# Delta stage of a graph and mixture network: two levels of a triangular inverse issued together on TensorE

## What was changed

The products `Zb` (step n) and `T` (step n - 1) become one entry of the list, `Zb and T`, in which the heads alternate between the two. `Z` and `U` move forward by about half a step against the state update, and `T` of a step is issued one step after its `Zb`. On VectorE most block columns come between `BA` of one step and `r` of the next; on ScalarE the low mask comes between `U copy` and `Zb copy`. The work of every engine stays the same, instruction for instruction.

```diff
-            MID, MAIN = 16.2, 17.2
+            MID, MAIN = 15.8, 17.2
...
-                return (("mask", -0.45), ("turn", -0.2), ("kq", -0.1), ("low mask", 0.08), ("gram", 0.21), ("decay", 0.25),
+                return (("mask", -0.45), ("turn", -0.35), ("kq", -0.25), ("low mask", 0.17), ("gram", 0.22), ("decay", 0.25),
                         ("exp", 0.35), ("weigh", 0.45), ("BA", 0.72))
...
-                for what, at in (*fronts(n), ("Z", MID + 0.005), ("Z copy", MID + 0.1), ("U", MID + 0.25), ("U copy", MID + 0.35),
-                                 ("Zb", MID + 0.5), ("Zb copy", MID + 0.6), ("T", MID + 0.75), ("T copy", MID + 0.85),
+                for what, at in (*fronts(n), ("Z", MID - 0.1), ("Z copy", MID), ("U", MID + 0.25), ("U copy", MID + 0.35),
+                                 ("Zb and T", MID + 0.41), ("Zb copy", MID + 0.45), ("T copy", MID + 1.46),
...
+            plan.append((NC + MID + 0.41, "Zb and T", NC))
...
-                    plan.append((first + int(at) + 0.4 + 0.78 * (at - int(at)), "block column", (q, k)))
+                    part = at - int(at)
+                    part = part + 0.5 if part < 0.18 else 0.76 + 0.66 * (part - 0.18)
+                    plan.append((first + int(at) + part, "block column", (q, k)))
...
+                    if what == "Zb and T":
+                        if n < NC:
+                            PE.wait_ge(*U_ready.at(n + 1))
+                        if n >= 1:
+                            PE.wait_ge(*Zb_ready.at(n))
+                        if n >= 2:
+                            PE.wait_ge(*T_ready.at(n - 1))
+                        for i in range(HG):
+                            if n < NC:
+                                t, g, hs, MA, MB = places(n)
+                                h = g * HG + i
+                                a = PE.matmul(bank[3][64:128, 256 + 64 * i:320 + 64 * i], BA[0:64, t % R, h, 0, 64:128],
+                                              Lf[0:64, t % 2, h, :], start=True, stop=True)
+                                if i == HG - 1:
+                                    a.then_inc(*Zb_done.up())
+                            if n >= 1:
+                                t, g, hs, MA, MB = places(n - 1)
+                                h = g * HG + i
+                                a = PE.matmul(bank[3][0:64, 256 + 64 * i:320 + 64 * i], Zb[64:128, (n - 1) % 2, i, :],
+                                              U[64:128, t % 2, h, 64:128], start=True, stop=True)
+                                if i == HG - 1:
+                                    a.then_inc(*T_done.up())
...
                     if what == "Z":
...
-                            PE.wait_ge(*T_ready.at(n))
+                            PE.wait_ge(*Z_ready.at(n))
...
                     if what == "U":
                         PE.wait_ge(*Z_ready.at(n + 1))
+                        if n >= 1:
+                            PE.wait_ge(*U_ready.at(n))
```

More of the change, by code:

```diff
@@ L2026, in tensor @@
                             a.then_inc(*gate_done.up())
-                    if what not in ("turn", "decay", "gram", "Z", "U", "Zb", "T", "through", "solve", "sums"):
+                    if what not in ("turn", "decay", "gram", "Z", "U", "Zb and T", "through", "solve", "sums"):
+                        continue
+                    if what == "Zb and T":
[20 more added lines that the diff above has]
+                                    a.then_inc(*T_done.up())
                         continue
@@ L2089, in tensor @@
                         a.then_inc(*U_done.up())
[L2090 to L2101, removed]
                     if what == "through":
```

## The program it belongs to

```python
def step(S, x):
    qt, kt, vt, bt, gt = x
    S = S * jnp.exp(gt)[..., None, None]
    kv = jnp.einsum('bhk,ebhkv->ebhv', kt, S)
    delta = (vt[None] - kv) * bt[..., None]
    S = S + kt[None, :, :, :, None] * delta[..., None, :]
    ot = jnp.einsum('bhk,ebhkv->ebhv', qt * scale, S)
    return (S, ot)
S0 = jnp.zeros((E, Bs, H, DK, DV), jnp.float32)
_, o = jax.lax.scan(step, S0, xs)
```

## The kernel as it stood

| what | us |
|---|---|
| median of 3 runs (3234.3 to 3257.41) | 3238.14 |
| the profiled execution | 3234.17 |
| span of that execution in the trace | 3232.3 |
| TensorE matmul busy | 2943.3 (91%) |
| VectorE busy | 1675.3 (52%) |
| ScalarE busy | 1127.2 (35%) |
| GpSimd busy | 1485.3 (46%) |

### One profiled run, no edit

The page is one execution under the profiler, slowest core; times in us unless marked ns, Lnnn a source line. Parts: engine busy times, 40 slices in busy tenths (PEclk is TensorE's granted clock), DMA queues, the critical chain, the costliest instruction groups (busy, mean ns, idle before and its releaser), DMA issues.

```text
span 3232.3 us, 46069 instructions
## 1 busy us (share of the span) xinstructions
PE 2943.3 (91%) x16081; PEld 1689.6 (52%) x16081; DVE 1675.3 (52%) x3820; ACT 1127.2 (35%) x2501; POOL 1485.3 (46%) x1471
## 2 busy tenths in 40 slices
PE   6999999988899899869999998999999999999828
PEld 3433566667677644447777764444533333444424
DVE  7633365578344432268777633442267777521361
ACT  3312422288122222435666431220044444331201
POOL 0565656488644537633333204544566666200004
PEclk9999999999999999979999998999999999999959
DMA  5400001120111234434454444211176666500404
GB/s 172 139 19 5 7 25 49 46 71 16 39 45 44 73 129 158 169 99 123 128 140 125 126 140 153 80 61 37 51 210 205 198 198 197 160 0 26 182 0 131
DMA packets 275961, 321.38 MB, mean 99 GB/s; under 512 B 155807, under 2 KB 193569, under 8 KB 275732
## 3 DMA queue, kind: packets, MB, share of 16 engines
q1 hardware_dynamic: 219684, 182.57, 18.6%
q0 software_dynamic: 51840, 134.60, 13.4%
q10 hardware_dynamic: 4208, 1.25, 0.2%
HBM read 215.75 MB, written 104.60 MB: 99 GB/s over the span
## 4 chain that ended last, share of the span: by engine, by line
PE 75%; issue 10%; DVE 6%; POOL 4%; ACT 3%; DMA 2%; SPq 0%; ACTq 0%; POOLq 0%; DVEq 0%
PE bank L2714 8%; PE bank L1522 5%; PE bank L2706 5%; PE bank L708 4%; PE bank L1117 4%; PE bank L1301 3%; PE bank L2377 3%; PE bank L2868 3%; PE bank L2861 3%; PE bank L439 3%; PE bank L731 2%; PE bank L762 2%; PE bank L2357 2%; PE bank L1311 2%; PE bank L858 2%
## 5 line engine op out<-in xcount | busy, mean ns | idle before, releaser
L2686 POOL DMA_INDIRECT conv_src<-xn_rows,keep x288 | 272.2, 945 | 176.4 <-DVE conv_msg L2752 111.1
L291 POOL DMA_INDIRECT sorted_bias<-perf_rec,place x256 | 259.1, 1012 | 145.6 <-PE bank L708 90.6
L2714 PE MATMUL bank<-conv_msg,conv_hot 128*128 128x512 f32 x576 | 273.0, 597 | 0.6 <-ACT conv_msg L2733 0.6
L2752 DVE TENSOR_TENSOR conv_msg<-bank,conv_src 128x512 f32<-128x512 f32 x288 | 185.6, 686 | 47.1 <-PE bank L2706 47.1
L1933 POOL TENSOR_TENSOR delta_dec<-delta_dec,rates_of 128x512 f32<-128x512 f32 x64 | 68.1, 1064 | 288.9 <-ACT delta_dec L1985 288.9
L666 POOL DMA_INDIRECT sorted_edge<-rec,place x128 | 126.8, 990 | 140.7 <-PE bank L1362 75.1
L2733 ACT ACTIVATE conv_msg<-conv_msg 128x1024 f32<-128x1024 f32 x144 | 152.0, 1055 | 102.1 <-DVE conv_msg L2752 102.1
L1117 PE MATMUL bank<-bias_prod,bias_hot 128*128 128x256 f32 x640 | 148.2, 387 | 25.3 <-ACT bias_hot L1070 12.8
L2706 PE MATMUL bank<-conv_we,conv_eT 64*128 64x512 f32 x576 | 164.6, 649 | 0.7 <-ACT conv_eT L2730 0.7
L1101 POOL TENSOR_TENSOR bias_prod<-bias_col,bias_rec 128x512 f32<-128x512 f32 x128 | 147.3, 1180 | 16.4 <-PE bank L1117 15.8
L1117 PEld LDWEIGHTS bank<-bias_prod,bias_hot 128*128 128x128 f32 x640 | 120.2, 192 | 53.8 <-issue 28.5
(11 more groups left out here) (502 smaller groups left out, 6646.3 us busy)
## 6 DMA issues: line engine op xcount, KB each, us to landing
keep<-slot_qkv SPq DMA_DIRECT2D x32, 512.0 KB, 4.0
delta_kv<-slot_qkv SPq DMA_DIRECT2D x32, 512.0 KB, 4.0
sorted_edge<-sort_pad SPq DMA_DIRECT2D x8, 1440.0 KB, 7.2
keep<-sorted_edge SPq DMA_DIRECT2D x18, 640.0 KB, 4.9
slot_out<-delta_o SPq DMA_DIRECT2D x64, 128.0 KB, 2.1
conv_src<-xn_rows,keep POOLq DMA_INDIRECT x288, 3.6
X<-in_x SPq DMA_DIRECT2D x4, 1024.0 KB, 11.2
sorted_bias<-perf_rec,place POOLq DMA_INDIRECT x256
```

Source lines behind the costliest of these rows:

```text
L291: POOL.indirect_dma_start(out=sorted_bias, out_offset=bass.IndirectOffsetOnAxis(ap=place[:, 0, c:c + 1], axis=0), in_=rec0[:, c, :], in_of ...
L2686: POOL.indirect_dma_start(out=src[:, n % 4, j, :], out_offset=None, in_=xn_rows, in_offset=bass.IndirectOffsetOnAxis(ap=rec[:, g % 3, k + ...
L2714: a = PE.matmul(bank[n % 2][:, :], hot[:, g % 2, k + j, :], msg[:, q, j, :], start=j == 0, stop=j == 1)
L2752: DVE.tensor_tensor(msg[:, q, j, :], bank[2 + 2 * q + j][:, :], src[:, n % 4, j, :], ALU.add).then_inc(*raw.up())
```

## On the chip

Run time went down by 0.88%.

The changed kernel takes 3208.93 us (median of 4 runs, 3201.97 to 3215.71) against 3238.95 us (4 runs, 3234.3 to 3257.41). The ratio is 0.9912, 95% interval 0.9888 to 0.9937: faster by 0.9%, about 30 us by the medians.

What follows compares the result with a forecast made beforehand. TensorE sets the steady pace, VectorE the steps with the largest columns. Some 14 us from six batches plus a few from the last sixteen steps made 17 us less: 3221 us, 3203 to 3240 us in 8 of 10 cases.

Steps and rivals of the forecast that it cites:

- six batches of eight steps: Steady part of the delta stage: eight steps fall from 65.5 to about 63 us, some 14 us over six batches.
- Both products in about 0.7 us, 0.65 us less per step: Zb and T on TensorE, using opposite array quarters: both in about 0.7 us; at most 42 us in 64 steps.
- The steps with large block columns: Steps where VectorE inverts blocks: those with the largest columns stay at VectorE's own 8 to 9 us, limiting the gain.
- The last sixteen steps a few more: Last sixteen steps, with gate products between: a few us more gain beside the some 14 us from six batches.
- The columns that moved behind the products of keys: On VectorE, moved columns stand ahead of r, for which solve waits, so part of the gain is lost; no separate size.
- The strongest way to lose: Blocks' copy and two transfers no longer fit before Z; with r late, eight batches each lose 4 us more: 3258 us.

## Looking back

### Why the prediction was right, and what it had wrong

**The main cause.** The kernel became faster because TensorE works on the two 64 x 64 products Zb and T at the same time. Together they take 0.69 us instead of 0.67 + 0.68 us, and a light step, one that only TensorE bounds, falls from 7.79 to 7.06 us. With all the rest of the change in place but the two products apart, such a step is 7.67 us, eight steps take 65.9 us as against 65.5 us before, and the kernel takes 3230.5 us, against 3208.9 us with the whole change and 3237.7 to 3242.5 us (medians of three series) before. By these medians the separation costs 22 of the 30 us. By the ratios to the kernel before (0.9956, interval 0.9929 to 0.9983, against 0.9912, interval 0.9888 to 0.9937) it costs 0.0044 or 14 us of 28 us. At like mean clocks (0.959 and 0.961 of full speed) it costs 15 to 21 us. Part of the rest is overlap as well: in the last sixteen steps no other product comes between the two in that run, and they overlapped there too (steps of 7.08 us, against 7.42 us before and 6.87 us with the whole change). The new order by itself gains nothing in the steady part.

**The forecast of 3221 us, in a range of 3203 to 3240 us, held the measured 3208.9 us; it was 12 us too slow.** It forecast 17 us, the medians moved by 30 us, the ratio's interval stands for some 20 to 36 us, and at a mean clock of 0.959 the two kernels differ by 21 to 25 us. The 17 us were a sum of about 14 us from six batches of eight steps and about 3 us from the last sixteen steps. By the runs the first term is too large and the second too small (both below), so part of the sum's nearness is luck.

**Both products in about 0.7 us, 0.65 us less per step: right.** Measured 0.69 us for both, and 0.73 us less per light step. Of these 0.73 us, 0.61 us go when the two products are put apart and 0.12 us belong to the rest of the order.

**The steps with large block columns, the pairs of operations with which VectorE inverts the blocks, stay where VectorE puts them, so that eight steps fall from 65.5 us to about 63 us only: right in kind, a little too much.** Undisturbed groups of eight took 62.9 to 64.2 us, though eight light steps would be 56.5 us. That is 1.9 us less in the mean, so six batches make 11.5 us instead of 14 us. TensorE's waits for VectorE before `solve`, the product with the inverse, grew from 7.7 to 20.7 us in 32 steps. With sixteen of the thirty columns left out they fell to 8.5 us, eight steps to about 60.2 us and the kernel to 3181 us. So these columns hold the steps for 3.4 us in eight, and 3.7 us above eight light steps remain; 2.1 us of those are again waits for VectorE, which still has fourteen columns.

**"The last sixteen steps a few more", about 3 us in the sum: mis-sized.** From step 48 to step 62 the trace shows 113.5 us instead of 122.8 us, 9.3 us. VectorE has the columns of one batch there, in the first six of these steps, and behind them the step beside the gate products went from 7.42 to 6.87 us; 0.55 us in each of fifteen steps would be 8.3 us. The lower clock was granted there for 14.5 us, in the kernel before for 17.0 us, so a small part of the 9.3 us may be the clock. The first eight steps, one of the six batches of the sum, gave 4.4 us in the traces (68.17 to 63.76 us), but 2.8 us of that lie in one step in which the clock stood at its lower level in the kernel before.

**The columns that moved behind the products of keys were named as a cost, since `r`, for which `solve` waits, stands behind them: not borne out, and perhaps of the wrong sign.** With the columns alone put back, the kernel took 3227.9 us, 19 us more by the medians, 8 us more by the ratios to the kernel before, whose intervals overlap, and 2 to 8 us more at like clocks. The waits before `solve` fell then by 0.6 us in eight steps (17.9 us in 31 steps, against 20.7 us in 32), so the cost that was named is there, but small, and the kernel was not faster without it. What the step left out is that VectorE's work is not equally long wherever it stands. In the trace a column operation of 228 elements took 1.12 us next to GpSimd's products and one of 220 elements 0.39 us behind BA. Of 240 such operations, 41 took over 0.48 us in the kernel before and 30 in the changed one; 0.41 us is what the largest takes undisturbed. That this is what makes the old places slower is argued and not shown, for with the new places and the two products apart only 19 of 239 took so long.

**The strongest way to lose, a trip of the blocks that no longer fits before Z, the first of the four products that join the blocks, with 4 us lost in each batch: a real wait, far smaller.** Z waits 2.5 us for the transfer of a block in 32 steps, nothing before; that is 0.6 us a batch. One of these waits, 1.61 us long, was followed by a fall of the clock, and that one batch took 67.79 us, 4.2 us more than the undisturbed ones. With the columns back at their old places Z's waits are 6.2 us in 31 steps. The 3258 us named for this case do not follow from its words: 4 us in each of eight batches above 3238 us would be 3270 us.

**What stays open.** How much of the loss with the columns back is the collision with GpSimd, how much Z's wait and how much the clock; and how much of the 30 us by the medians is owed to the runs' clocks, since only one run of the changed kernel has the same mean clock as runs of the kernel before.

### What to carry to other kernels

Two small products that use opposite quarters of TensorE's array were worth an alternating order here even though one of them had to wait for the next step of the pipeline; to have them next to each other already gave more than half of the time saved on the pair (0.39 of 0.66 us). Before such a gain is counted for every step, set the other engines' work in the same step beside it: here 5.8 us were to be had in eight steps (8 x 0.73 us) and 1.9 us were kept, the rest lost mostly to waits for VectorE (3.3 us). And see whether VectorE's operations on two operands stand beside GpSimd's: one of 228 elements took 1.12 us there and 0.40 us elsewhere, 2.8 times as long. What that is worth in the kernel's time these runs do not settle.

### What the runs showed of the hardware

**By its records TensorE started a product ahead of older ones in the opposite quarter.** With four Zb products and then four T products in the program, the records show T's first instructions at 1623.94 us, 1624.05 us and 1624.11 us, among the last Zb instructions (1623.99, 1624.05, 1624.11 us). The Trainium skill, page "TensorE: Matmul & The Clock Gate", section "Part 3: Packing small matmuls — row/col tiling", says that matmuls start and end strictly in program order. These records differ from it: T's first instruction starts 0.05 us ahead of the next Zb instruction and 0.17 us ahead of the last. The shorter step (7.34 us, against 7.67 us with the two apart) fits the records.

**The clock fell behind some of TensorE's waits.** In the changed kernel TensorE waited 2.0 us for VectorE before the `solve` at 1588.47 us; then this is the view by stretches of 4 us (busy time and instructions of PE, PEld, DVE, ACT and POOL, the granted clock, the share of the DMA engines, GB/s):

```profile
1584.00:1588.00 4.00, 2.47 (x29) 1.57 (x27) 3.86 (x14) 2.52 (x7) 0.81 (x1) 1.00 0.42 111
1588.00:1592.00 4.00, 3.53 (x37) 3.04 (x38) 3.93 (x8) 1.52 (x4) 1.95 (x3) 0.66 0.33 96
1592.00:1596.00 4.00, 4.00 (x48) 3.75 (x47) 3.51 (x12) 1.68 (x6) 0.00 (x0) 0.50 0.59 102
1596.00:1600.00 4.00, 4.00 (x30) 2.83 (x29) 1.79 (x8) 1.17 (x4) 0.00 (x0) 0.56 0.28 103
1600.00:1604.00 4.00, 4.00 (x75) 3.56 (x75) 1.95 (x5) 2.35 (x6) 2.61 (x3) 1.00 0.00 0
```

From 1589.3 us on, 10.2 us were run at 1.2 GHz, and the step took 11.50 us instead of about 8.35 us. The other fall of the clock in the changed kernel between 1480 and 1780 us came at 1684.8 us, behind Z's wait of 1.61 us for a transfer that ended at 1682.5 us; the only one in the kernel before came at 1532.2 us, behind a wait of 1.36 us for VectorE that ended at 1530.2 us. But not every such wait was followed by one: of those over 1.3 us it was two of six in the changed kernel and one of four in the kernel before. In that stretch the lower level was granted for 3.4 us in the kernel before, for 17 us in the changed one, for 17 us with the two products apart, for 20 us with them side by side and not alternating, and for 34 us with the columns at their old places. With sixteen columns left out it was not granted there at all, neither with the two products paired nor apart, though one wait of 1.69 us for a transfer stands there too. So it is likely, and not proved, that TensorE's waits in the heavy steps cost twice. What the clock costs shows in the four runs of the changed kernel: mean granted clock 0.959, 0.961, 0.963 and 0.963 at 3215.71, 3211.18, 3206.69 and 3201.97 us.
